# Four stages of a fused transformer kernel merged into one block and pipelined over batches

**Trace summary.** The page is one execution under the profiler, slowest core; times in us unless marked ns, Lnnn a source line. Parts: engine busy times, 40 slices in busy tenths (PEclk is TensorE's granted clock), DMA queues, the critical chain, the costliest instruction groups (busy, mean ns, idle before and its releaser), DMA issues. The chain is left out here.

```text
span 958.7 us, 11721 instructions
## 1 busy us (share of the span) xinstructions
PE 861.5 (90%) x3956; PEld 541.7 (57%) x3956; DVE 566.8 (59%) x980; ACT 339.2 (35%) x560; POOL 229.5 (24%) x306
## 2 busy tenths in 40 slices
PE   7889999998579999989999987896989899999986
PEld 5534444443368888878886444642755555565442
DVE  4677777762578999955652017264535667756552
ACT  2556666663232222233421123400243333333310
POOL 3544455510222221212210002002201122322111
PEclk9989999998589999999999899897989999999997
DMA  8684444300222232224219100000440111110000
GB/s 237 219 283 147 165 158 163 103 1 1 94 89 88 90 114 103 66 96 145 88 44 349 30 0 1 1 0 1 99 130 23 26 44 44 34 31 26 12 11 23
DMA packets 33589, 81.00 MB, mean 84 GB/s; under 512 B 7106, under 2 KB 13124, under 8 KB 30692
## 3 DMA queue, kind: packets, MB, share of 16 engines
q1 hardware_dynamic: 30640, 76.72, 24.6%
q10 hardware_dynamic: 2900, 3.66, 1.2%
HBM read 62.92 MB, written 2.10 MB: 68 GB/s over the span
## 5 line engine op out<-in xcount | busy, mean ns | idle before, releaser
L505 DVE TENSOR_REDUCE mx<-ps 128x4 f32<-128x512 f32 x128 | 84.2, 685 | 39.5 <-PE ps L354 38.8
L844 POOL TENSOR_TENSOR RW<-RW,RB 128x1024 f32<-128x1024 f32 (+1 forms) x28 | 53.2, 1899 | 189.6 <-DMA RB<-in_base 189.6
L454 ACT ACTIVATE PT<-ps 128x512 f32<-128x512 f32 x128 | 73.1, 597 | 49.6 <-PE ps L375 49.1
L874 PE MATMUL ps<-XH,WH 128*128 128x512 f32 x224 | 69.8, 394 | 5.7 <-DVE WLO L864 5.7
L855 ACT ACTIVATE WH<-RB 128x1024 fp32r<-128x1024 f32 (+1 forms) x28 | 23.7, 846 | 143.1 <-DVE RB L861 105.5
L1947 ACT ACTIVATE PT<-ps 128x512 f32<-128x512 f32 x64 | 38.2, 597 | 99.4 <-PE ps L1832 98.6
L874 PE MATMUL ps<-XLO,WH 128*128 128x512 f32 x224 | 69.5, 391 | 0.0
L874 PE MATMUL ps<-XH,WLO 128*128 128x512 f32 x224 | 69.4, 391 | 0.0
L375 PE MATMUL ps<-Q,KB 128*128 128x512 f32 x128 | 65.1, 528 | 4.6 <-ACT Q L458 2.6
L354 PE MATMUL ps<-KB,Q 96*128 96x512 f32 x128 | 56.9, 460 | 11.3 <-DVE mx L505 7.8
L864 DVE TENSOR_TENSOR WLO<-RB,WH 128x1024 fp32r<-128x1024 f32 (+1 forms) x28 | 31.0, 1109 | 45.5 <-ACT WH L855 45.5
(11 more groups left out here) (307 smaller groups left out, 1779.3 us busy)
## 6 DMA issues: line engine op xcount, KB each, us to landing
SW<-in_w SPq DMA_DIRECT2D x7, 1536.0 KB, 6.6
SB<-in_base SPq DMA_DIRECT2D x7, 1536.0 KB, 9.9
Q<-QH SPq DMA_DIRECT2D x120, 64.0 KB, 2.0
RW<-in_w SPq DMA_DIRECT2D x14, 512.0 KB, 3.7
RB<-in_base SPq DMA_DIRECT2D x14, 512.0 KB, 4.5
Q<-QL SPq DMA_DIRECT2D x60, 64.0 KB, 2.0
RW<-in_w SPq DMA_DIRECT2D x14, 256.0 KB, 2.9
RB<-in_base SPq DMA_DIRECT2D x14, 256.0 KB, 3.3
```

What stands on the lines that cost most here:

```text
L454: nc.scalar.activation(s.PT[:, j % DEPTH, :], ps[:, 2 + j % 2, :], ACT.Exp, scale=SCALE).then_inc(exp_done, 1)
L505: nc.vector.tensor_reduce(s.mx[:, q, g, 0:HL], ps[:, j % 2, :].rearrange("p (h k) -> p h k", h=HL), AX.X, ALU.max).then_inc(s_taken, 1)
L844: nc.gpsimd.tensor_tensor(part(s.RW, first, p), part(s.RW, first, p), part(s.RB, first, p), ALU.subtract).then_inc(diff_done, 1)
L874: last = nc.tensor.matmul(ps[:, 4 * p + 2 * m + h, :], w[:, p, m, c * P:(c + 1) * P], x[:, c, 4 * h:4 * h + 4, :].rearrange("p b t -> p (b ...
```

**Timings so far.**

| | before |
|---|---|
| median of three runs | 960.02 us |
| the profiled execution's own time | 960.93 us |
| its span | 958.7 us |
| TensorE busy (PE) | 861.5 us, 90% |
| VectorE busy (DVE) | 566.8 us, 59% |
| ScalarE busy (ACT) | 339.2 us, 35% |
| GpSimd busy (POOL) | 229.5 us, 24% |

**Reference program.**

```python
# sublayer 3: text attention
Q = jnp.einsum('btx,dx->btd', layernorm(x), Wq) + bq
K = jnp.einsum('bpx,dx->bpd', ctx, Wk) + bk
x = x + jnp.einsum('btp,bpd->btd', softmax(Q @ K.T * 512 ** -0.5), ctx)

# sublayer 4: 8 experts of rank 16 beside a main product; xf is layernorm(x) as (1024, 512)
h = relu(layernorm(xf @ gw1.T + gb1) * ln_gamma + ln_beta)
gates = h @ gw2.T + gb2
top_v, top_i = jax.lax.top_k(gates, 2)
counts = onehot(top_i).sum(axis=0)              # over all 1024 tokens
w = onehot(top_i) * softmax(top_v) * (counts <= capacity)
main = xf @ weight.T
lora = ((xf @ lora_A) * w) @ lora_B * ALPHA
x = x + main + lora

# sublayers 5 to 8: attention with 32 heads and 8 key heads, dense + routed experts,
# plain attention over ctx, dense product with dequantised weights
```

**Change tried.** The four blocks after sublayer 2 and `back_end` become one block, `after_ffn`, in which every engine has one queue of instructions. Sublayers 3 and 4 run as a pipeline over batches: in slot b TensorE forms the text scores of batch b, the gates' and main products of batch b - 2, and the output of the text attention of batch b. The main product has a PSUM bank of its own for each batch and is added to x at once; the rank-16 correction is added later, after the gates, in an addition of its own. The gates are worked out in two halves of four batches. The corrections and the layer norm of sublayer 5 are spread over the prologue and the first pass of the loop. The two bias vectors that were 64 one-column TensorE products are now row products and sums on VectorE, from transposed copies of Wq and Wk that are loaded for it (1 MB each). The bias scores are formed in four strips of 32 columns and enter the text scores as a fifth product, no longer as a VectorE addition. The helper functions for the gates on VectorE hold the same operations as before, for half of the batches at a time, and are not shown.

```diff
+    def pe_bias_dot(pe):
+        pe.wait_ge(dot_made, 1)
+        pe.wait_ge(dq_taken, DC)
+        nc.tensor.matmul(ps[:, Y, 0:1], s.ones[:, :], s.bqk[:, 0:1], start=True, stop=True).then_inc(dot_ready, 1)
+
+    def pe_bias_scores(pe, h):
+        pe.wait_ge(v_spread, 1)
+        pe.wait_ge(rp_taken, h)
+        for c in range(DC):
+            last = nc.tensor.matmul(ps[32 * c:32 * c + 32, T_BANK, :], s.vrep[:, c, :], s.ctxT[:, c, 4 * h:4 * h + 4, :].rearrange("p b k -> p (b k)"), start=True, stop=True)
+        last.then_inc(rp_ready, 1)
+
+    def pe_text_scores(pe, b):
+        pe.wait_ge(xt_taken, TURN["L", b] + 1)
+        pe.wait_ge(g_taken, DC if b < HALF else 2 * DC)
+        pe.wait_ge(rp_taken, 1 if b < HALF else 2)
+        pe.wait_ge(t_taken, b)
+        for c in range(DC):
+            nc.tensor.matmul(ps[:, SMALL, 0:P], X_T["L"][:, c * P:(c + 1) * P], s.G[:, c, b, :], start=(c == 0), stop=False)
+        nc.tensor.matmul(ps[:, SMALL, 0:P], s.ones[:, :], s.RP[:, b, :], start=False, stop=True).then_inc(t_scored, 1)
+
+    def pe_text_turn(pe, b):
+        pe.wait_ge(t_exp, b + 1)
+        nc.tensor.transpose(ps[:, SMALL, 0:P], s.E[:, 0, :], s.ident).then_inc(t_turned, 1)
+
+    def pe_text_out(pe, b):
+        if b == 0:
+            pe.wait_ge(ctx_in, 16)
+        pe.wait_ge(t_taken, b + 1)
+        pe.wait_ge(t_added, b)
+        nc.tensor.matmul(ps[:, DEN, :], s.EWT[:, 0, :], s.ctx[:, b, :], start=True, stop=True).then_inc(t_ready1, 1)
+
...
+    def pe_gates(pe, b):
+        if b == 0:
+            pe.wait_ge(weights_in, WEIGHTS_IN)
+        pe.wait_ge(xt_taken, TURN["M", b] + 1)
+        pe.wait_ge(ag_taken, b)
+        for c in range(DC):
+            last = nc.tensor.matmul(ps[:, PV, 0:160], X_T["M"][:, c * P:(c + 1) * P], s.ag1[:, c, :], start=(c == 0), stop=(c == DC - 1))
+        last.then_inc(ag_ready, 1)
+
+    def pe_main(pe, b):
+        if b == 0:
+            pe.wait_ge(dot_taken, 1)
+        pe.wait_ge(main_added, b)
+        for c in range(DC):
+            last = nc.tensor.matmul(ps[:, Y, :], X_T["M"][:, c * P:(c + 1) * P], s.w1f[:, c, :], start=(c == 0), stop=(c == DC - 1))
+        last.then_inc(main_ready, 1)
+
...
+    def pe_lora_turn(pe, b):
+        pe.wait_ge(w_made, b + 1)
+        if b == 0:
+            pe.wait_ge(kl_done, 1)
+        else:
+            pe.wait_ge(w_taken, b)
+        if b >= 4:
+            pe.wait_ge(max_rows, 1)
+        nc.tensor.transpose(ps[:, SMALL, 0:P], s.tw[:, b % 2, :], s.ident).then_inc(w_turned, 1)
+
+    def pe_lora(pe, b):
+        pe.wait_ge(w_taken, b + 1)
+        if b == 0:
+            pe.wait_ge(kl_done, 2)
+        elif b == 1:
+            pe.wait_ge(v_done, 2)
+        else:
+            pe.wait_ge(w_added, b - 1)
+        nc.tensor.matmul(ps[:, (DEN, Y)[b % 2], :], s.twT[:, b % 2, :], s.lB1, start=True, stop=True).then_inc(w_ready, 1)
+
     def pe_turn(pe, kind, b):
...
+    def act_biases(act):
+        act.wait_ge(dot_ready, 1)
+        nc.scalar.activation(s.bqk[:, 1:2], ps[:, Y, 0:1], ACT.Copy, scale=1.0 / P).then_inc(dot_taken, 1)
+        act.wait_ge(v_step, 5)
+        nc.scalar.activation(s.vrep[:, :, :], s.v1[:, 0:4].unsqueeze(2).broadcast_to([P, DC, 32]), ACT.Copy).then_inc(v_spread, 1)
+
...
+    def act_bias_scores(act, h):
+        act.wait_ge(dot_taken, 1)
+        act.wait_ge(rp_ready, h + 1)
+        nc.scalar.activation(s.RP[:, 4 * h:4 * h + 4, :].rearrange("p b k -> p (b k)"), ps[:, T_BANK, :], ACT.Identity, bias=s.bqk[:, 1:2], scale=1.0 / 32).then_inc(rp_taken, 1)
+
+    def act_text_weights(act, b):
+        act.wait_ge(t_neg, b + 1)
+        act.wait_ge(t_turned, b)
+        act.wait_ge(t_added, b)
+        nc.scalar.activation(s.E[:, 0, :], ps[:, SMALL, 0:P], ACT.Exp, bias=negm[:, 1:2], scale=D ** -0.5, accum_out=den[:, 1:2]).then_inc(t_exp, 1)
+
...
+    def act_text_turned(act, b):
+        act.wait_ge(t_turned, b + 1)
+        act.wait_ge(t_ready1, b)
+        nc.scalar.activation(s.EWT[:, 0, :], ps[:, SMALL, 0:P], ACT.Copy).then_inc(t_taken, 1)
+
...
+    def dve_bias_vectors(dve):
+        link = linked(dve, v_step)
+        link(nc.vector.tensor_tensor(s.bqk[:, 4:8], s.cols1[:, 0:4], s.cols1[:, 4:8], ALU.mult))
+        nc.vector.tensor_reduce(s.bqk[:, 0:1], s.bqk[:, 4:8], AX.X, ALU.add).then_inc(dot_made, 1)
+        dve.wait_ge(wt_in, WT_IN)
+        link(nc.vector.tensor_tensor(s.wkT1, s.wkT1, s.bq_row.unsqueeze(1).broadcast_to([P, DC, D]), ALU.mult))
+        link(nc.vector.tensor_reduce(s.v1[:, 0:4], s.wkT1, AX.X, ALU.add))
+        link(nc.vector.tensor_tensor(s.wqT1, s.wqT1, s.bk_row.unsqueeze(1).broadcast_to([P, DC, D]), ALU.mult))
+        link(nc.vector.tensor_reduce(s.v1[:, 4:8], s.wqT1, AX.X, ALU.add))
+
...
+    def dve_text_out(dve, b):
+        dve.wait_ge(t_exp, b + 1)
+        link["dve"](nc.vector.reciprocal(rd[:, 1:2], den[:, 1:2]))
+        dve.wait_ge(t_ready1, b + 1)
+        nc.vector.scalar_tensor_tensor(s.X[:, b, :], ps[:, DEN, :], rd[:, 1:2], s.X[:, b, :], ALU.mult, ALU.add).then_inc(t_added, 1)
+
+    def dve_main(dve, b):
+        dve.wait_ge(main_ready, b + 1)
+        nc.vector.tensor_tensor(s.X[:, b, :], ps[:, Y, :], s.X[:, b, :], ALU.add).then_inc(main_added, 1)
+
...
+    def dve_lora(dve, b):
+        dve.wait_ge(w_ready, b + 1)
+        nc.vector.tensor_tensor(s.X[:, b, :], ps[:, (DEN, Y)[b % 2], :], s.X[:, b, :], ALU.add).then_inc(w_added, 1)
...
         def _(sp):
+            for to, of in wt_loads:
+                sp.dma_start(to, of).then_inc(wt_in, 16)
+            sp.dma_start(s.ctxT[:, :, :, :], t["ctxT_all"]).then_inc(ctxT_in, 16)
+            sp.dma_start(s.ctx[:, :, :], t["ctx"]).then_inc(ctx_in, 16)
+            for to, of in weight_loads:
+                sp.dma_start(to, of).then_inc(weights_in, 16)
+            sp.wait_ge(mt_ready, DC)
             for to, of in small_loads:
                 sp.dma_start(to, of).then_inc(small_in, 16)
             pack_keys(sp, 0)
             pack_queries(sp, 0, (2, 3))
             pack_keys(sp, 1)
             pack_queries(sp, 1, range(4))
+            sp.wait_ge(w_made, 1)
             for to, of in big_loads:
                 sp.dma_start(to, of).then_inc(big_in, 16)
             for b in range(NB + 3):
...
         def _(pe):
+            pe_dequantised(pe)
+            pe_fold(pe)
+            pe_bias_dot(pe)
+            for n in range(DC):
+                pe_folded_keys(pe, n)
+            pe_turn(pe, "L", 0)
+            for h in range(2):
+                pe_bias_scores(pe, h)
+            for b in range(NB + 2):
+                if there(b + 1):
+                    pe_turn(pe, "L", b + 1)
+                if there(b):
+                    pe_text_scores(pe, b)
+                if b < 2:
+                    for n in range(2):
+                        pe_folded_keys(pe, DC + 2 * b + n)
+                if there(b - 2):
+                    pe_gates(pe, b - 2)
+                    pe_main(pe, b - 2)
+                if there(b - 1):
+                    pe_turn(pe, "M", b - 1)
+                if there(b):
+                    pe_text_turn(pe, b)
+                    pe_text_out(pe, b)
+            pe_keys(pe, 0)
+            pe_keys(pe, 1)
+            pe_counts(pe)
+            pe_vectors(pe, 0)
+            pe_lora_turn(pe, 0)
+            pe_lora(pe, 0)
+            pe_vectors(pe, 1)
+            pe_lora_turn(pe, 1)
             pe_turn(pe, "A", 0)
-            pe_keys(pe, 0)
+            pe_lora(pe, 1)
             pe_queries(pe, 0)
+            pe_lora_turn(pe, 2)
+            pe_lora(pe, 2)
             pe_turn(pe, "A", 1)
-            pe_keys(pe, 1)
-            pe_vectors(pe, 0)
+            pe_lora_turn(pe, 3)
+            pe_lora(pe, 3)
             for j in range(J):
                 pe_scores(pe, 0, j)
+            pe_max_turn(pe, 0)
             pe_queries(pe, 1)
-            pe_max_turn(pe, 0)
-            pe_vectors(pe, 1)
+            pe_lora_turn(pe, 4)
+            pe_lora(pe, 4)
+            pe_lora_turn(pe, 5)
+            pe_lora(pe, 5)
             for b in range(NB + 3):
                 core, ahead, scores, C, D_, E_ = there(b), there(b + 2), there(b + 1), there(b - 1), there(b - 2), there(b - 3)
                 if core:
...
+                act_folded_keys(act, n)
+            act_turned(act, "L", 0)
+            act.wait_ge(step, 1)
+            nc.scalar.activation(s.ladj[:, 1, :], s.ladj[:, 0, :], ACT.Ln).then_inc(log_done, 1)
+            for h in range(2):
+                act_bias_scores(act, h)
+            for b in range(NB + 2):
+                if there(b + 1):
+                    act_turned(act, "L", b + 1)
+                if there(b):
+                    act_text_weights(act, b)
+                if b < 2:
+                    for n in range(2):
+                        act_folded_keys(act, DC + 2 * b + n)
+                if there(b - 2):
+                    act_gates(act, b - 2)
+                if there(b - 1):
+                    act_turned(act, "M", b - 1)
```

(166 more changed lines are left out.)

555 lines of the change are left out of this document (171 added, 384 removed).

**Estimate beforehand.** TensorE was taken to bound the kernel, but with holes. Terms: 13 us from the bias part, 14 of idle time, 2 for the clock, less 2 in the loop, sum 27 us, giving 933 us, range 921 to 946.

**Effect.** Run time went down by 2.3%.

| | before | after |
|---|---|---|
| median | 959.29 us (4 runs, 956.10 to 960.46) | 936.96 us (4 runs, 934.45 to 938.83) |
| ratio | | 0.9765, 95% interval 0.9739 to 0.9790 |
| span of the profiled execution | 958.7 us | 932.7 us |
| TensorE busy | 861.5 us | 837.7 us |
| VectorE busy | 566.8 us | 585.4 us |

What follows compares the result with a forecast made beforehand.

Steps and rivals of the forecast that it cites:

- bias part: Block before the attention: one-column products go, 8.6 us, about 1.5 for the clock, about 2.8 from bias scores; 13 together.
- idle time: TensorE around block ends, softmax latencies and gates' small VectorE steps: of 20.2 + 3.9 us idle, about 14 returns.
- clock: Granted clock of 0.83 and 0.85 rises a little, worth about 2 us; 1.5 more counted with the one-column products.
- loop: Loop takes on the moments of five batches and the last two expert corrections: 2 us lost, as TensorE sets it.
- bias scores: Block before the attention: four 32-column strips side by side, plus a small product per batch, save about 2.8 of 7.3 us.
- copy of the attention weights: Per batch, a wait of about 1 us stays, because ScalarE copies one 0.60 us transposed tile before the attention weights.
- The overlap: Attention stages: main product fills the softmax latency, keys and values the gates' chain; part of about 14 us idle returning.
- The way to end slower: Batches serial through one PSUM bank, over 5 us extra wait each, or VectorE's loop chain grows: about 968 us; slower 0.03.

Runs made afterwards that it cites:

- a better place for the gates: Kernel after, text attention of all batches before gates' and main products, and the first four batches' VectorE gate steps behind the last layer norm: 950.31 us, ratio 0.9931.
- two-phase run: Kernel after, still one block, with text attention of all eight batches first and gates' and main products of all batches after it: 955.91 us, ratio 0.9953.

**Why the prediction was right on the time and wrong on where it comes from.**

The forecast was 933 us in a range of 921 to 946, and 936.96 was measured. It came from the sum of 13 us for the bias part, 14 for idle time of TensorE and 2 for its clock, less 2 in the loop.

What made the kernel 22.3 us faster has two parts. Taking two bias vectors off TensorE gives 9 to 10 us. The other 12 come with the merged block, and only because it runs as a pipeline: with the text attention of all batches ahead of all gates' and main products, in the same block, the kernel took 955.9 us, and 950.3 with a better place for the gates, which is no less than the 949.4 us of the kernel before with nothing but the two vectors moved.

**The bias part, 13 us forecast: right for the vectors, wrong for the bias scores.** The two vectors were 64 one-column TensorE products. Moved to VectorE alone, in the kernel before, they made it 10.1 us faster (959.5 to 949.4); put back alone in the kernel after, they made it 9.0 us slower (937.0 to 945.9). Forecast were 8.6 us for the products, read from a window that began 1.5 us behind the first of them, and 1.5 for the clock. The products take 9.5 us, and the context product behind them took 30.1 us before and 28.1 after: the granted clock was 0.68 over the products, and the first passes of the context product began 0.85 to 0.99 us apart, from the seventh on 0.43. The bias scores in four strips of 32 columns gained nothing on balance. They took 7.0 us of TensorE before and take 2.1 in strips and 3.1 for the fifth product of the text scores: 1.8 us saved in work where 2.8 were forecast. A new wait of 2.3 us stands between the strips of the two halves of the batches, because ScalarE loads a function table and waits for small weights that landed 13.0 us after their issue, behind the large ones.

**Idle time, 14 of 24.1 us to return: this step failed.** Between the start of the folding and the loop TensorE idled 26.0 us before and 23.9 after, 2.1 less. What was forecast to go did go: the waits at the starts of blocks, 12.8 us, and those for the exponentials, 3.0. But one in-order queue per engine made new waits of nearly the same sum, and I counted only the first of them: 6.3 us for the copy of the attention weights (forecast, about 8), 6.2 for the copies of the expert corrections, 2.9 for the maxima in the prologue, 2.3 for the bias scores, 3.2 behind VectorE's steps on the gates. At least 7.8 us of them are the order of work and not its amount. With two pairs of instructions swapped, so that the attention weights are copied before the transposed rows, the waits for that copy fell by 5.0 us and the kernel took 930.25 us, 6.7 less; with ScalarE freed from issuing six transfers, TensorE's wait of 3.57 us before the fourth correction fell to 0.74, though the time did not change clearly (935.9 us, runs 14 us apart).

**The overlap, forecast to fill the softmax holes: right as a mechanism, and more is on it than was said.** The two kernels without it took 955.9 and 950.3 us, 19 and 13 us over the kernel after. About 6 us of it are softmax holes. The rest is the chain of small VectorE steps for the gates, which held the layer norms in the first variant (2.06 and 4.13 us) and the counts in the second (10.2 us). How this rest divides is open, since the two variants' intervals overlap. How much the missing barriers give by themselves was not tried.

**The clock, 3.5 us forecast (2, and 1.5 in the bias part): about that, but not where it was expected.** TensorE's busy time ahead of the loop fell by 20.8 us, where 14.9 were forecast (11.4 of work and 3.5 for the clock). Of the 20.8, 9.8 are the vectors' products and the sum beside them, 1.8 the bias scores and 1.9 two corrections of eight that are now made in the loop. By the groups' own times the rest of the work is 3.5 us shorter: the context product 28.1 us and not 30.1, the keys 7.0 and not 9.8, the transposes 11.4 and not 13.8, but the main product 29.5 and not 28.2 and the first scores 5.2 and not 3.4. The last 3.8 us are no clock: by the ends that the profile gives the products, neighbours of different groups overlap for 12.4 us now and did for 8.6 before, and the forecast had no term for it. The keys stood behind a hole of 6.2 us before and follow the main product without one now: their passes of 512 columns began 0.85 us apart behind the hole and 0.43 us apart in the kernel after. The Trainium skill, in "TensorE: Matmul & The Clock Gate", section "What's actually happening", describes two rates of the engine, 1.2 and 2.4 GHz, the lower of which is the default until activity releases it. The trace agrees in the ratio, 0.85 to 0.43.

**The loop, 2 us lost forecast: no loss is seen.** It is 1.2 us shorter (259.0 to 257.8) although two corrections of eight are made there and VectorE is busy in it for 155.2 us and not 148.8. TensorE's busy time in it fell from 232.3 to 230.8 us, and the granted clock is 0.97 and not 0.95. The size is uncertain: in the traces of the variants of the kernel after, the same loop took 252.8 to 259.3 us, at a granted clock of 0.99 to 0.96.

So the time was met by luck, because errors met. Idle time gave 12 us less than forecast; TensorE's busy time gave 5.9 more, most of it closer packing and moved corrections, and the loop 3.2 more, which takes the forecast 27 to the 24 us that the two traces show for these parts. The way to end slower, a serial chain through one PSUM bank, did not come: a slot of the pipeline is 8.50 us, of which TensorE is busy for all but 0.75. Its price was also too small by its own terms: 5 us in each of eight batches would be 973 us, and not 968.

**What to carry to other kernels.**

Before counting idle time as a gain of merging stages, write down each engine's new queue and ask at every wait which instruction stands in front of the one that is waited for; here that order was worth 6.7 us for two swaps. Tiny TensorE products cost their own time and the clock of what follows, so a matrix-vector product whose inputs are ready early belongs on an idle VectorE. A long chain of small steps needs something to run beside: moving it out of one hole opens another.

**What the runs showed of the hardware.**

- The clock was low after waits of about 2 us and less. With ScalarE freed from issuing the six transfers, TensorE waited 0.74 us ahead of the first scores, 2.15 among them and 1.23 behind them, and the second queries' product that followed took 5.92 us at a granted clock of 0.62, where the first took 3.73 at 1.00 with the same 32 passes. In the kernel before, waits of 0.64, 0.34 and 0.68 us stood there, and it took 5.36 us at 0.68. In the two-phase run eight main passes took 4.84 us behind a wait of 2.06 (clock 0.73) and 6.18 behind one of 4.13 (clock 0.57), instead of 3.60 at 1.00.
- The same loop, with the same instructions, took 252.8 to 259.3 us in six profiled executions, and its granted clock was 0.99 in the shortest and 0.96 in the longest. A difference of a few us between two single traces may be no more than this.
- Four products into four strips of 32 rows run side by side: eight passes over 512 columns took 1.06 us, where sixteen full ones took 7.03, 3.3 times as long for each. The Trainium skill, in "TensorE: Matmul & The Clock Gate", section "Measured speedup vs the span model", has 2.38 for three such strips; here four gave more, 3.3.
- SyncE's issue of a transfer mostly took 0.3 to 0.6 us, but 4.26 and 3.90 us for two loads that were queued behind large ones, and two loads of under 25 KB issued at the end of them landed 13.0 and 14.5 us later. VectorE waited 12.9 us for the later of the two.
